# Centred rows from the residual's own sum, deviation applied later, turned rows in more PSUM banks, and six weight folds moved into the ramp of latent attention

## The diff under test

Feed-forward and latent attention no longer take mean and variance by bn_stats. The residual add sums its rows as it writes them (accum_out), and one DVE operation forms D * x - sum, the centred rows times D = 256. In the feed-forward those rows are quantised as they are, since the quantisation takes any scale out; ACT squares them with a sum, POOL forms (sum / D + D*D*EPS) ** -0.5, and the factor enters in adeq, behind the first matmul. In latent attention the centred rows are turned and multiplied without the deviation, which enters as the scale of the exponential and a factor on the negated maximum. Turned rows go to one bank per piece, and DVE and ACT copy the pieces side by side: two pieces for a row of 256, four for the hidden 1024. The folds move: 3, 3, 6, 9, 10 done by "set 3", "set 4", "norm", "h1" and "y" (before 4, 5, 9, 12 and, by "y", 16), and the last six two at a time in steps 1 to 3 of the latent pipeline. The queries of pairs 1 and 3 use bank 5 instead of bank 2, the values of the last pair bank 6. In the drain PE does values before output. Two filler matmuls fewer stand behind the feed-forward's first matmul, two root tables are not loaded, and POOL's split of the first experts starts a step later.

```diff
--- before.py
+++ after.py
@@ -146,8 +146,9 @@
 C_STEPS = HP + max(LAG.values())
-PE_ORDER = ("heads", "turned", "scores", "queries", "output", "values", "reduced")
-ACT_ORDER = ("heads", "split", "scores", "values", "reduced")
+PE_ORDER = ("heads", "turned", "scores", "queries", "folds", "output", "values", "reduced")
+PE_DRAIN = ("turned", "values", "output")
+ACT_ORDER = ("heads", "folds", "split", "scores", "values", "reduced")
 POOL_ORDER = ("scaled", "queries")
 DVE_ORDER = ("turned", "scores", "queries", "sums")
@@ -160,13 +161,15 @@
 FOLD_KINDS = ("keys", "output")
 FOLDS = HP * len(FOLD_KINDS)
-FOLDED = {"set 1": 1, "set 2": 2, "set 3": 4, "set 4": 5, "norm": 9, "h1": 12, "turned": 13, "y": 16}
+FOLDED = {"set 1": 1, "set 2": 2, "set 3": 3, "set 4": 3, "norm": 6, "h1": 9, "y": 10, "step 1": 12, "step 2": 14, "step 3": 16}
 POINTS = list(FOLDED)
-FOLD_BANK = (7, 7, 7, 3, 4, 7, 5, 3, 4, 7, 6, 3, 1, 0, 6, 3)
-FOLD_BY_DVE = (7, 8, 9, 10, 13, 15)
-
-WARM = {"start": 24, "scores": 4, "attn": 3, "norm": 1, "gelu": 4, "y": 1, "router": 10}
+FOLD_BANK = (7, 7, 7, 3, 4, 7, 3, 7, 6, 3, 0, 1, 3, 4, 3, 4)
+FOLD_BY_DVE = (7, 8)
+
+TURNED_BANK = (4, 5, 0, 1)
+
+WARM = {"start": 24, "scores": 4, "attn": 3, "norm": 1, "gelu": 2, "y": 1, "router": 10}
 def folds_before(point):
@@ -190,6 +193,16 @@
 def in_order(stages, i):
     return [(stage, p) for stage in stages for p in at_step(i, stage)]
+
+
+def query_bank(p):
+
+    return 5 if p in (1, 3) else 2
+
+
+def values_bank(p):
+
+    return 6 if p == HP - 1 else 5
 class OwnSteps:
...
@@ -491,6 +507,14 @@
                 nc.gpsimd.tensor_scalar(cols, cols, w_scale[:, 0:1], ROUND, ALU.mult, ALU.add).then_inc(w_rounded, 1)
+            def inverse_deviation(sum_ready, root_ready):
+
+                g.wait_ge(sum_ready, 1)
+                own(nc.gpsimd.tensor_scalar(var_eps[:], sq_sum[:], 1.0 / D, D * D * EPS, ALU.mult, ALU.add))
+                last = nc.gpsimd.tensor_tensor(rstd[:], var_eps[:], minus_half[:], ALU.pow)
+                last.then_inc(root_ready, 1)
+
+            inverse_deviation(b_var, b_root)
             g.wait_ge(par2_in, 16)
             g.wait_ge(tg_ready, 1)
             own(nc.gpsimd.tensor_tensor(b2_gain[:], param("b2"), tg[:, 2:3].broadcast_to([P, D]), ALU.mult))
@@ -510,6 +534,7 @@
             own(nc.gpsimd.tensor_tensor(kv_r[:, :, 0:DC], ctx_sb[:], cosk, ALU.mult))
             own(nc.gpsimd.tensor_tensor(kv_r[:, :, 0:DC], kv_r[:, :, 0:DC], kvtmp[:], ALU.add))
             nc.gpsimd.tensor_copy(kv_r[:, :, DC:2 * DC], kv_r[:, :, 0:DC]).then_inc(kv_ready, 1)
+            inverse_deviation(c_var, c_root)
@@ -539,8 +564,8 @@
                 for stage, p in in_order(POOL_ORDER, i):
                     stages_pool[stage](p)
-                if 2 <= i < 2 + 2 * AHEAD:
-                    low_of_half(i - 2)
+                if 3 <= i < 3 + 2 * AHEAD:
+                    low_of_half(i - 3)
         def root(act, var_ready, root_ready):
@@ -644,27 +669,33 @@
             act.wait_ge(unround_ready, 1)
             signs(0, 1, 0, HID)
             signs(0, 2, HID, KD * HID).then_inc(wq_ready, 1)
-            warm(ACT.Sqrt)
             copy_folds("set 4")
-            act.wait_ge(b_var, 1)
-            nc.scalar.activation(guard[:], var_eps[:], ACT.Sqrt, scale=(TINY / 127.0) ** 2)
-            root(act, b_var, b_root)
+            warm(ACT.Gelu)
+
+            def squared(ready, done):
+                act.wait_ge(ready, 1)
+                nc.scalar.activation(squares[:], xn[:], ACT.Square, accum_out=sq_sum[:]).then_inc(done, 1)
+
+            squared(xb_ready, b_var)
+            act.wait_ge(aT_ready, 2)
+            nc.scalar.activation(aT[:, 1], bank[5][:, 0:P], ACT.Copy, bias=-ROUND).then_inc(aT_act, 1)
             copy_folds("norm")
-            warm(ACT.Gelu)
             for n in range(2):
                 act.wait_ge(pre_ready, n + 1)
                 nc.scalar.activation(hid[:, n], pre[:, n], ACT.Gelu).then_inc(gelu_done, 1)
             signs(1, KD + 1, 0, KD * HID).then_inc(wq_ready, 1)
-            act.wait_ge(hT_turned, 2)
-            nc.scalar.activation(hqT[:, 1], bank[5], ACT.Copy, bias=-ROUND).then_inc(hqT_act, 1)
-            warm(ACT.Sqrt)
             copy_folds("h1")
-            copy_folds("turned")
+
+            for n in range(2):
+                act.wait_ge(hT_turned, 2 * n + 2)
+                nc.scalar.activation(hqT[:, n, D:2 * D], bank[TURNED_BANK[2 * n + 1]][:, 0:D], ACT.Copy, bias=-ROUND).then_inc(hqT_act, 1)
+            warm(ACT.Exp)
             act.wait_ge(kvT_ready, 1)
-            nc.scalar.copy(keys_c[:], bank[5][:, 0:T]).then_inc(keys_c_sb, 1)
-            root(act, c_var, c_root)
+            nc.scalar.copy(keys_c[:], bank[1][:, 0:T]).then_inc(keys_c_sb, 1)
+            squared(xc_ready, c_var)
+            act.wait_ge(hT_ready, 2)
+            nc.scalar.copy(hT[:, 1], bank[5][:, 0:P]).then_inc(hT_act, 1)
             copy_folds("y")
-            warm(ACT.Exp)
             def exps_c(p):
                 act.wait_ge(lneg_ready, p + 1)
@@ -673,7 +704,7 @@
                 for j in range(2):
                     h = 2 * p + j
                     last = nc.scalar.activation(probs[p % 4][:, j], bank[j][:, 0:T], ACT.Exp, bias=lneg[:, h:h + 1],
-                                                accum_out=lsum[:, h:h + 1])
+                                                scale=rstd[:], accum_out=lsum[:, h:h + 1])
                 last.then_inc(lexp_done, 1)
             def evacuate_heads(p):
@@ -692,7 +723,7 @@
                 act.wait_ge(lpv_done, p + 1)
                 if p >= 2:
                     act.wait_ge(lout_done, p - 1)
-                nc.scalar.copy(ctxT[p % 2][:], bank[5][:, 0:P]).then_inc(ctxT_sb, 1)
+                nc.scalar.copy(ctxT[p % 2][:], bank[values_bank(p)][:, 0:P]).then_inc(ctxT_sb, 1)
             def split_high(q, half):
                 act.wait_ge(e_in[q], 16)
@@ -712,7 +743,10 @@
             stages_act = {"heads": evacuate_heads, "scores": exps_c, "values": evacuate_ctx, "reduced": evacuate_q}
             for i in range(C_STEPS):
                 for stage in ACT_ORDER:
-                    if stage == "split":
+                    if stage == "folds":
+                        if f"step {i}" in FOLDED:
+                            copy_folds(f"step {i}")
+                    elif stage == "split":
                         for n, step_of_half in enumerate(SPLIT_STEPS):
                             if step_of_half == i:
                                 split_high(*divmod(n, 2))
@@ -795,14 +829,17 @@
                         pe.wait_ge(negmax_ready, QH)
                     if FOLD_BANK[n] == 6:
-                        pe.wait_ge(aT_sb, 1)
+                        pe.wait_ge(aT_dve, 1)
                     if FOLD_BANK[n] in (4, 5):
                         pe.wait_ge(pT_sb_dve, SETS)
                         pe.wait_ge(pT_sb_act, SETS)
-                    if FOLD_BANK[n] in (0, 1):
-
-                        pe.wait_ge(pre_ready, 2)
+                    if FOLD_BANK[n] == 0:
+
+                        pe.wait_ge(hqT_dve, 2)
+                    if FOLD_BANK[n] == 1:
+
+                        pe.wait_ge(keys_c_sb, 1)
                     copied_out(FOLD_BANK[n], n)
                     {"keys": fold_keys, "output": fold_output}[kind](p, fold_home(n)[1]).then_inc(folded, 1)
@@ -909,38 +946,38 @@
             last.then_inc(wout_done, 1)
             weight_sum(1)
             folds("norm")
-            pe.wait_ge(oT_sb, 2)
-            keep_clock(WARM["norm"], bank[0])
+            pe.wait_ge(x1_done, 1)
+            keep_clock(WARM["norm"], bank[1])
             pe.wait_ge(a_rnd_ready, 1)
             for k in range(KD):
-                last = nc.tensor.transpose(bank[6][:, k * P:(k + 1) * P], a_rnd[:, k * P:(k + 1) * P], ident)
-            last.then_inc(aT_ready, 1)
-            pe.wait_ge(aT_sb, 1)
+                nc.tensor.transpose(bank[6 - k][:, 0:P], a_rnd[:, k * P:(k + 1) * P], ident).then_inc(aT_ready, 1)
+            pe.wait_ge(aT_dve, 1)
+            pe.wait_ge(wq_ready, 1)
             for n in range(2):
-                if n == 0:
-                    pe.wait_ge(wq_ready, 1)
                 for k in range(KD):
+                    pe.wait_ge((aT_dve, aT_act)[k], 1)
                     last = nc.tensor.matmul(bank[n], aT[:, k], w1q[:, k, n * HALF:(n + 1) * HALF],
                                             start=(k == 0), stop=(k == KD - 1))
                 last.then_inc(h1_ready, 1)
             folds("h1")
             keep_clock(WARM["gelu"], bank[2])
-            for bank_next in (4, 5):
-                copied_out(bank_next)
-            for n in range(2):
+            copied_out(4, folds_before("step 1"))
+            pe.wait_ge(pre_ready, 2)
+            for quarter in range(4):
+                n, at = divmod(quarter, 2)
                 pe.wait_ge(h_rnd_ready, n + 1)
-                for c in range(HK // 2):
```

(119 more changed lines are left out.)

## What the kernel has to compute

```python
x = x + tanh(g_xattn[0]) * L0_xattn(layernorm(x), ctx, ctx, ...)      # grouped-query attention, 16 heads
x = x + tanh(g_ffn[0])   * L0_ffn(layernorm(x), w1, b1, w2, b2)       # quantised feed-forward, hidden 1024
x = x + tanh(g_xattn[1]) * L1_xattn(layernorm(x), ctx, Wq, w_kc_q, w_kc_kv, W_qr, W_kr, Wo)   # latent attention
x = x + tanh(g_ffn[1])   * L1_ffn(layernorm(x), router, experts, ...) # 64 experts, top 8, and a shared one

def layernorm(x, eps=1e-5): return (x - mean(x)) / sqrt(var(x) + eps)

def L0_ffn(x, w1, b1, w2, b2):
    def act_quant(x): scale = 127 / clip(max|x| per row, 1e-5); return clip(round(x * scale), -128, 127) / scale
    h = gelu(act_quant(x) @ ternary(w1).T + b1)
    return act_quant(h) @ ternary(w2).T + b2

def L1_xattn(x, kv_c, ...):
    q_big = rope(einsum(x @ Wq.T, w_kc_q))                # per head, 192 wide
    kv_r  = rope(kv_c)
    scores = einsum(q_big @ W_qr, kv_r @ W_kr)            # per head, 64 wide
    ctx = softmax(scores) @ kv_r
    return (ctx @ w_kc_kv.T).reshape(B, S, H * K) @ Wo.T
```

## The kernel as it stood

| | |
|---|---|
| median of 3 runs | 137.84 us (137.02 to 138.22) |
| profiled execution: its own time | 136.81 us |
| its span (slowest core; the cores 134.1 to 135.0) | 135.0 us |
| busy, share of the span | PE 122.7 us (91%), DVE 87.8 (65%), ACT 79.5 (59%), POOL 41.5 (31%) |
| chain that ended last, by engine | PE 76%, DVE 13%, ACT 4%, POOL 3%, issue 3% |
| granted TensorE clock | 1.0 on all cores (0.999 on two) |
| DMA | 25.21 MB, about 330 GB/s up to 80 us |

### One profiled run, no edit

How to read it: one execution, slowest core, us unless ns; L and a number is a source line. 1 busy time by engine, 2 the same in 40 slices (tenths; PEclk the granted TensorE clock), 3 DMA queues, 4 the chain that set the end, 5 groups by cost and what they waited for, 6 DMA issues and landing times.

```text
span 135.0 us, 2634 instructions; the slowest of 8 cores (134.1 to 135.0 us)
## 1 busy us (share of the span) xinstructions
PE 122.7 (91%) x904; PEld 85.9 (64%) x904; DVE 87.8 (65%) x210; ACT 79.5 (59%) x192; POOL 41.5 (31%) x74
## 2 busy tenths in 40 slices
PE   6997689997969679999999999779999999999992
PEld 2353467764445557767766666438788888888880
DVE  0755975699985346778877944057567877878521
ACT  4336898497569353665554472476467767767230
POOL 4470000603910014797897997000000000000000
PEclk9999999999999999999999999999999999999999
DMA  4999999999999999999999970000000000000001
GB/s 100 171 290 312 346 331 312 330 333 313 335 332 299 336 357 324 333 323 309 331 339 322 322 289 30 5 0 0 0 2 0 0 5 0 0 0 0 0 0 39
DMA packets 6476, 25.21 MB, mean 187 GB/s; under 512 B 1088, under 2 KB 1600, under 8 KB 6208
## 3 DMA queue, kind: packets, MB, share of 16 engines
q1 hardware_dynamic: 6048, 24.83, 57.1%
q10 hardware_dynamic: 416, 0.23, 0.7%
HBM read 24.92 MB, written 0.13 MB: 186 GB/s over the span
## 4 chain that ended last, share of the span: by engine, by line
PE 76%; DVE 13%; ACT 4%; POOL 3%; issue 3%; DVEq 0%; POOLq 0%
PE pair_bank L1095 16%; PE pair_bank L1120 10%; PE pair_bank L812 7%; PE pair_bank L974 4%; PE pair_bank L1049 3%; PE pair_bank L985 3%; PE pair_bank L1040 3%; PE pair_bank L872 3%; PE pair_bank L1021 3%; PE pair_bank L1109 3%; PE pair_bank L1031 3%; PE pair_bank L767 2%; PE pair_bank L988 2%; PE pair_bank L852 2%; PE pair_bank L1007 2%
## 5 line engine op out<-in xcount | busy, mean ns | idle before, releaser
L812 PE MATMUL pair_bank<-filler 128*128 128x512 bf16 x47 | 14.1, 452 | 1.3 <-POOL filler L452 1.3
L1365 DVE TENSOR_TENSOR act_u<-silu,pair_bank 128x256 f32<-128x256 f32 x16 | 6.7, 421 | 9.2 <-ACT silu L738 9.2
L526 POOL TENSOR_TENSOR own_cos<-own_cos,partner_sin 128x384 f32<-128x384 f32 x7 | 7.0, 998 | 17.5 <-DVE partner_sin L1305 17.5
L675 ACT ACTIVATE probs_all<-pair_bank,lneg 128x256 f32<-128x256 f32 x16 | 7.5, 470 | 7.3 <-DVE lneg L1313 7.3
L556 ACT ACT_TABLE_LOAD x8 | 10.3, 1283 | 1.9 <-issue 1.7
L738 ACT ACTIVATE silu<-pair_bank 128x256 f32<-128x256 f32 (+1 forms) x17 | 6.2, 373 | 7.5 <-PE pair_bank L1095 7.5
L812 PEld LDWEIGHTS pair_bank<-filler 128*128 128x128 bf16 x47 | 5.1, 113 | 8.8 <-issue 4.8
L974 PE MATMUL pair_bank<-hT,query_raw 128*128 128x128 f32 x64 | 8.7, 279 | 1.2 <-DVE hT L1288 0.6
L748 ACT COPY actT<-pair_bank 128x256 f32<-128x256 f32 x16 | 6.0, 373 | 5.6 <-PE pair_bank L1109 5.6
L974 PEld LDWEIGHTS pair_bank<-hT,query_raw 128*128 128x128 f32 x64 | 7.8, 192 | 1.7 <-issue 1.7
L367 POOL TENSOR_TENSOR own_low<-own_quads,w_high 128x256 fp32r<-128x256 f32 x12 | 8.8, 757 | 0.0
(11 more groups left out here) (226 smaller groups left out, 318.1 us busy)
## 6 DMA issues: line engine op xcount, KB each, us to landing
fold_raw<-experts SPq DMA_DIRECT2D x6, 768.0 KB, 26.1
fold_raw<-fold_w SPq DMA_DIRECT2D x8, 512.0 KB, 15.9
query_raw<-query_w SPq DMA_DIRECT2D x8, 448.0 KB, 19.0
own_quads<-experts SPq DMA_DIRECT2D x4, 768.0 KB, 20.5
query_raw<-experts SPq DMA_DIRECT2D x4, 768.0 KB, 19.0
w_raw<-w SPq DMA_DIRECT2D x2, 1024.0 KB, 10.4
w_raw<-experts SPq DMA_DIRECT2D x2, 768.0 KB, 19.8
par<-params SPq DMA_DIRECT2D x1, 640.0 KB, 20.4
```

What stands on the lines that cost most here:

```text
L526: nc.gpsimd.tensor_tensor(own_cos[p % 2][:], own_cos[p % 2][:], partner_sin[p % 2][:], ALU.add).then_inc(roped, 1)
L675: last = nc.scalar.activation(probs[p % 4][:, j], bank[j][:, 0:T], ACT.Exp, bias=lneg[:, h:h + 1], accum_out=lsum[:, h:h + 1])
L812: nc.tensor.matmul(free_bank, filler[:, 0:P], filler[:], start=True, stop=True)
```

## Forecast, written ahead of the run

One chain through PE, DVE and ACT from 25 to 87 us was taken to bound the gain. Net 3.9 - 2.5 + 0.7 = 2.1 us gave 135.7 us; predicted 135.8 us, range 134.2 to 137.7 us.

## Timing with the edit

Run time went up by 1.3%.

| | before | after |
|---|---|---|
| median | 137.43 us (4 runs) | 139.07 us (4 runs, 138.84 to 139.94) |
| ratio to before | | 1.0126, 95% interval 1.0077 to 1.0175: slower by 1.3% |
| profiled execution: span of the slowest core | 135.0 us | 137.0 us |
| cores, from shortest to longest | 134.1 to 135.0 | 135.2 to 137.0 |
| mean granted TensorE clock | 0.999 to 1.000 | 0.988 on core 2, 0.998 to 1.000 elsewhere |

The account below looks back on a forecast made before the run.

Parts of the forecast that it names:

- The extra factor on the maximum: In latent attention's drain: the added multiplication was to cost 0.1 to 0.2 us, against about 0.8 us won there.
- the work runs at full granted clock: From 25 to 87 us: one chain through PE, DVE and ACT was assumed to run at full granted clock.
- The gain in front of latent attention: From attention to the first heads: the changes together were to save 3.9 us.
- Attention: On attention's chain: an output fold of 0.58 us goes, with the keys fold behind it 0.7 us saved.
- the way from the second matmul to the first heads: Behind the feed-forward: 3.4 us were to shrink to about 2.2 without statistics, root and two folds, saving 1.2 us.
- The norm of the feed-forward: Before the feed-forward's first matmul: statistics of 0.83 us go, adeq and weight scale move; 1.2 us saved.
- the three folds: In the feed-forward's norm: three folds left on PE were to hold back part of the gain, leaving 1.2 us.
- The hidden rows: Between turning and second matmul: a 0.45 us fold goes and quartered copies overlap the turning; 0.8 us saved.
- the ramp grows by 2.5 us with six folds: First latent steps, 18.2 us with 1.6 idle: six folds add 3.6 us of PE work, 2.5 us net growth.
- The second query bank: In the ramp: it was to let PE fill the idle time except for some 0.5 us.
- the drain wins 0.8 us by its new order: Last latent steps: context copy waits of 0.28 us each and output work between values go, about 0.8 us.
- The rival named: ACT reloads tables around the squares, 1.28 us, twice on the path; with slow POOL power 138.6 us; slower by over 1%: 0.09.

## Review

### Why the prediction was wrong

The prediction was 135.8 us, faster by about 2 us; the kernel became slower by 1.6 us (137.43 to 139.07, ratio 1.0126, interval 1.0077 to 1.0175). The main cause is that the deviation, put off in latent attention, came back as a small DVE operation and a slower exponential inside the loop that bounds the last steps. With these left out, and so a wrong softmax, the changed kernel took 136.56 instead of 139.07 us. The second cause is TensorE's clock: two filler matmuls stood fewer behind the feed-forward's first matmul, and some core fell to the lower level for a while in 23 of 25 runs with two fillers there, of the changed kernel and its variants. With four fillers it took 137.75 us, and with both causes away 135.24 us, 0.9855 of the kernel before (137.05 us beside it). So some 1.8 us of gain lay under a loss of 3.8 us. That this is near the 2.1 us forecast is in part luck, as the terms below show.

- **The extra factor on the maximum was priced at 0.1 to 0.2 us in the drain.** This is the step that failed most. Together with the slower exponential it took 2.2 us there: the last stretch of latent attention, from PE's query product with the folded keys for the sixth of eight pairs to the residual add, measured 16.98 us with them and 14.74 us without. Another 0.2 us fell on the ramp, the first steps of the pipeline over the pairs. The price was one instruction's length, counted once. But the scores on PE, maxima and factor on DVE, exponential and copied queries on ACT and the next scores form a loop over the pairs, and the factor is paid at each turn in which PE has less than a loop's worth of other work. In the two middle steps PE's work hid it (9.0 us with and without); in the last three turns it did not. And its length depends on POOL: 0.23 us while POOL idled, up to 0.78 us beside POOL's operations, where it ended with one of them. With the factor moved to ACT, where it took 0.30 us each time, the kernel took 138.13 us: the last stretch was 1.2 us shorter and the ramp 0.3 us longer. The 1.2 us are the collision with POOL, as far as the lengths of the operations tell: in the last three turns the factor had taken 1.0 us more than undisturbed, and a rope addition on DVE beside it 1.05 us instead of 0.56. The other 1.0 us of the 2.2 are the added operations themselves, the exponential among them (0.47 us before and 0.56 after, as its scale is now a tensor); what each of the two costs alone was not run. Nor was it run whether POOL's split of the experts' weights, which the change had moved a step later, would have kept out of the factor's way where it stood before.
- **That the work runs at full granted clock was taken for granted, and the two fillers were not weighed.** They stood in the diff. In the stretch from 36.0 to 40.5 us of the profiled run, around the turning of the hidden rows and the feed-forward's second matmul, the slowest core had a granted clock of 0.64, mostly the lower level of 1.2 GHz, after PE had done two fillers and idled 1.76 us; its eight transposes took 1.68 us instead of 1.17 and the second matmul 1.91 instead of 1.06. The cause is shown by the kernel with four fillers, where nine of ten runs had all cores at 0.998 or more. Why one core falls and a neighbour with longer idle time does not is left open.
- **The gain in front of latent attention was put at 3.9 us; it was 2.9 us** (medians of the eight cores). Attention gave 0.85 us where 0.7 was forecast, and the way from the second matmul to the first heads 1.3 where 1.2 was. The norm of the feed-forward gave 0.3 instead of 1.2 us: the rounding of the centred rows indeed came 0.87 us sooner, but PE then was still busy with the weight sum and three folds, and the way from rounding to the first bias add grew from 2.27 to 2.83 us. The forecast had named the three folds and priced them too low. The hidden rows, from their rounding to the end of the second matmul, gave 0.45 instead of 0.8 us. Here POOL was in the way once more: the two roundings on DVE (128x512, in SBUF) took 0.48 us each on core 3 before, when POOL was done with the keys' rope, and 0.68 us each after, when it was not; this way took 2.91 us there, and 2.68 us on a core at full clock where POOL had finished (core 1 of the kernel with the factor on ACT).
- **That the ramp grows by 2.5 us with six folds came out, by two errors that cancel.** It grew from 18.21 to 20.82 us, 0.2 of it by the factor and the exponential; in the kernel before with the folds alone moved and fillers in their old place, to 20.65 us. But PE's work grew by 3.0 and not 3.6 us (16.57 to 19.53), and its idle time fell from 1.6 to 1.3 and not to 0.5 us. The second query bank, which was to fill it, did nothing that shows: the ramp is 20.64 us with two query banks and the deviation left out, and 20.65 us with one. The loss by folds was forecast and does not explain the miss.
- **That the drain wins 0.8 us by its new order fits.** Without the deviation's operations the last stretch is 14.74 us, against 15.65 us before, and PE's waits for the context copy are gone from it. The order was not changed alone in any run.
- **The rival named, tables reloaded around the squares, did not happen.** Table loads of this kind fell from 8 to 6, and the power on POOL took 0.55 to 0.72 us, off the path. The kernel became slower by another way than the one named.

The Trainium skill, page "SBUF — State Buffer", section "Who interferes with whom", says that a DVE `tensor_scalar` between SBUF operands can take the pair of ports that it shares with GpSimd, as an exclusive lock held for a whole instruction, and that the one that starts second waits. The trace agrees: the factor, two elements wide, ended within 0.02 us of a POOL operation, at 74.66 and 83.05 us on core 2; at 83.05 it had waited out a second one, which POOL began at 82.31, 0.04 us behind the factor. The same page of the Trainium skill says that a `tensor_reduce` on trn2 never does this. The trace agrees: on core 3 the maxima of the hidden rows, read from SBUF, took 0.69 us both at 34.27 and at 35.18, in the midst of POOL operations that ended at 35.50 and 36.19 us.

The Trainium skill, page "ScalarE: Activation LUTs", section "What ACT_TABLE_LOAD costs", states that each per-partition pointer operand adds about 93 ns to an ACTIVATE. The trace agrees: the exponential, whose bias was one already, went from 470 to 560 ns in the mean with the scale as a second.

### What to carry to other kernels

Before a division is put off to a later stage, look at which loop the later stage is in: an operation of 0.2 us on a path walked once was exchanged for one in a loop walked eight times, and it was exposed wherever PE ran short of other work. A small DVE operation from SBUF to SBUF can cost the rest of what POOL is doing at that moment, and the next POOL operation too; on ACT it took the same 0.30 us each time, though the move cost 0.3 us in the ramp, which was not traced. And work that fills PE's idle time, folds and fillers alike, has two jobs: where it is taken out, look at the granted clock of every core, since the slowest one sets the time.

### What the runs showed of the hardware that was not expected

- A DVE operation on 128 x 2 elements took 0.23 us beside an idle POOL and up to 0.78 us beside a busy one, by how long POOL's operations still ran (0.23, 0.72, 0.24, 0.28, 0.54, 0.40 and 0.78 us on core 2); the last rope addition on DVE, with two SBUF operands, took 1.06 us after the change, beside POOL's split of the experts' weights, against 0.56 us before.
- In the kernel before it was POOL that paid for the same meeting: its two split operations at 75.02 us took 1.77 us together instead of 1.41, with DVE's rope addition at 75.64 in between.
- The clock falls core by core. With six folds taken from PE's waits in the kernel before, all eight cores fell (0.938 to 0.976) and the kernel took 144.82 us; with fillers in their place, two of eight in the profiled run. A core at 0.986 to 0.988 was 1.0 to 2.4 us longer than the median of its neighbours at full clock.
